# Two 16-head attention phases of a two-layer transformer kernel run as one stream of eight batches

**Profiler page.** How to read it: one execution, slowest core, us unless ns; L and a number is a source line. 1 busy time by engine, 2 the same in 40 slices (tenths; PEclk the granted TensorE clock), 3 DMA queues, 4 the chain that set the end, 5 groups by cost and what they waited for, 6 DMA issues and landing times. The chain is left out here.

```text
span 2828.1 us, 43540 instructions
## 1 busy us (share of the span) xinstructions
PE 2522.1 (89%) x14016; PEld 1613.5 (57%) x14016; DVE 1780.2 (63%) x4213; ACT 1221.6 (43%) x3441; POOL 830.4 (29%) x1252
## 2 busy tenths in 40 slices
PE   5589999999999999994399999839999999599997
PEld 3255666666666666643255556426555554488886
DVE  3468877887788778783367777825677876221222
ACT  1134444444444444552166656623656655111111
POOL 0044444444444444430034443402333333000000
PEclk8799999999999999996699999967999996799999
DMA  7512222222222222223311211241012112621110
GB/s 297 191 64 83 75 91 76 98 76 90 76 98 76 91 76 76 76 75 116 112 42 42 78 67 61 76 151 44 24 57 91 54 49 68 265 106 61 64 64 34
DMA packets 103218, 248.13 MB, mean 88 GB/s; under 512 B 19944, under 2 KB 24040, under 8 KB 98192
## 3 DMA queue, kind: packets, MB, share of 16 engines
q1 hardware_dynamic: 102912, 245.23, 24.1%
q10 hardware_dynamic: 80, 0.08, 0.0%
HBM read 165.00 MB, written 84.49 MB: 88 GB/s over the span
## 5 line engine op out<-in xcount | busy, mean ns | idle before, releaser
L333 POOL TENSOR_SCALAR gqa_w<-gqa_w,gqa_rs 128x128 f32<-128x128 f32 (+3 forms) x512 | 327.7, 646 | 671.9 <-DVE gqa_rs L288 671.3
L320 ACT ACTIVATE gqa_w<-bank,gqa_nmax 128x128 f32<-128x128 f32 (+3 forms) x512 | 270.0, 527 | 526.9 <-DVE gqa_nmax L275 526.1
L275 DVE TENSOR_REDUCE gqa_nmax<-bank 128x1 f32<-128x128 f32 (+3 forms) x512 | 246.8, 484 | 188.6 <-PE bank L229 187.6
L333 POOL TENSOR_SCALAR rec_w<-rec_w,rec_rs 128x128 f32<-128x128 f32 (+3 forms) x256 | 176.6, 701 | 321.2 <-DVE rec_rs L288 321.1
L808 PE MATMUL bank<-mlp_h,mlp_w 128*128 128x512 f32 (+1 forms) x1056 | 249.0, 393 | 23.1 <-DMA mlp_w<-w_work 22.2
L333 POOL TENSOR_SCALAR mha_w<-mha_w,mha_rs 128x512 f32<-128x512 f32 (+3 forms) x256 | 171.2, 680 | 327.9 <-DVE mha_rs L288 327.9
L808 PEld LDWEIGHTS bank<-mlp_h,mlp_w 128*128 128x128 f32 (+1 forms) x1056 | 197.5, 187 | 68.2 <-issue 23.8
L240 PE MATMUL bank<-all_ident,gqa_w 128*128 128x128 f32 x1280 | 233.3, 285 | 3.3 <-POOL gqa_w L333 2.3
L1147 PE MATMUL bank<-gqa_wo,gqa_ot 128*128 128x512 f32 x768 | 225.5, 418 | 9.7 <-ACT gqa_raw_kv L515 6.2
L1147 PE MATMUL bank<-gqa_wq,gqa_h 128*128 128x512 f32 x768 | 212.2, 414 | 23.2 <-DVE gqa_wq L1042 22.9
L225 PE MATMUL bank<-gqa_kt,gqa_qt 64*128 64x128 f32 (+3 forms) x1024 | 228.6, 483 | 3.0 <-ACT gqa_w L320 2.1
(11 more groups left out here) (227 smaller groups left out, 4916.5 us busy)
## 6 DMA issues: line engine op xcount, KB each, us to landing
gqa_h<-h_work SPq DMA_DIRECT2D x16, 2048.0 KB, 8.0
mlp_w<-w_work SPq DMA_DIRECT2D x11, 1536.0 KB, 25.7
gqa_x<-x_work SPq DMA_DIRECT2D x16, 1024.0 KB, 5.3
x_work<-gqa_x SPq DMA_DIRECT2D x16, 1024.0 KB, 4.6
mlp_h<-h_work SPq DMA_DIRECT2D x5, 2048.0 KB, 10.5
w_work<-gqa_lut_w SPq DMA_DIRECT2D x16, 528.0 KB, 3.1
h_work<-start_ln_hh SPq DMA_DIRECT2D x16, 512.0 KB, 3.5
h_work<-gqa_ln_hh SPq DMA_DIRECT2D x16, 512.0 KB, 3.1
```

Of the source, the lines that this page charges most:

```text
L275: dve.tensor_reduce(self.nmax[:, u % self.SMALL:u % self.SMALL + 1], self.scores(u)[:, 0:n * P], AX, ALU.max, negate=True).then_inc(self.s ...
L320: act.activation(self.w[:, u % self.WR, 0:n * P], self.scores(u)[:, 0:n * P], ACT.Exp, bias=self.nmax[:, k:k + 1], accum_out=self.sums[:, ...
L333: pool.tensor_scalar(w, w, self.rs[:, k:k + 1], 1.0, ALU.mult, ALU.mult).then_inc(self.s_norm, 1)
```

**Old kernel.**

- median of 3 executions: 2834.56 us (2827.69 to 2836.75)
- profiled execution: 2829.9 us, span in the trace 2828.1 us
- TensorE busy: 2522.1 us, 89% of the span
- VectorE busy: 1780.2 us, 63%
- ScalarE busy: 1221.6 us, 43%
- GpSimd busy: 830.4 us, 29%

**Task.**

```python
x = x + ga * _L0_attn_ref(h, ...)             # 32 heads, grouped keys
h = _layernorm(x, axis=-1) * (1 + cb) + sb
x = x + gb * _L0_ffn_ref(h, Wa, Wp, w_std, w_rec)   # 16 heads of 32, mask tril, weights scaled first
mod = (_silu(L1_c) @ L1_wmod)...
h = _layernorm(x, axis=-1) * (1 + ca) + sa
x = x + ga * _L1_attn_ref(h, Wq, Wk, Wv, Wo)        # 16 heads of 32, mask triu(.., 1)
h = _layernorm(x, axis=-1) * (1 + cb) + sb
x = x + gb * _L1_ffn_ref(h, lut, gate_idx, up_idx, down_idx)   # weights = lut[idx]
...
# _L1_attn_ref
q, k, v = x @ Wq, x @ Wk, x @ Wv              # each split into 16 heads
logits = jnp.einsum('bhqd,bhkd->bhqk', q, k) * scale
attn = jax.nn.softmax(jnp.where(mask, logits, mask_value), axis=-1)
out = jnp.einsum('bhqk,bhkd->bhqd', attn, v)  # heads joined again
return out @ Wo
```

**Change tried.** The two calls become one call with eight batches (NB = 2 * B): batches 0 to 3 are those of rec, 4 to 7 those of mha. Mask, order of the tiles and placement now depend on the unit. There is no block end, no clearing and no refill between batch 3 and batch 4. The weights of batches 4 to 7 are loaded within the iterations of batches 3 and 4, into buffers that are free for a while (the layer norm's output buffer, the two slots of v), and split in 16 pieces at named steps. The columns of scale and shift of all eight batches are loaded at the start.

```diff
--- before.py
+++ after.py
-        self.bank, self.hd, self.lower, self.ring = bank, hd, lower, pt_ring
-        self.ident, self.ident_b, self.mask, self.last_col, self.row_fix = consts
+        self.bank, self.hd, self.ring = bank, hd, pt_ring
+        self.ident, self.ident_b, self.mask_lower, self.mask_upper, self.last_col, self.row_fix = consts
...
+        self.lower_units = lower_its * self.units
...
+    def lower(self, u):
+        return u < self.lower_units
...
-        return (0, i + 1) if self.lower else (i, TT - i)
+        return (0, i + 1) if self.lower(u) else (i, TT - i)
...
-            pe.matmul(self.scores(v)[:, diag * P:(diag + 1) * P], self.ident_b[:, :], self.mask[:, :],
+            pe.matmul(self.scores(v)[:, diag * P:(diag + 1) * P], self.ident_b[:, :],
+                      (self.mask_lower if self.lower(v) else self.mask_upper)[:, :],
...
-def build_mha(nc, c, bank, consts, lower, weights, lookup, h_dram, x_dram, mod_dram, which, next_norm):
+def build_heads(nc, c, bank, consts, rec_srcs, mha_srcs, lookup, h_dram, x_dram, gate_row, next_norm):
...
+    NB = 2 * B
...
-    fl = Flow(c, bank, B, NH, HD, lower, 4, 6, (1, 3, 4), consts, 6)
+    fl = Flow(c, bank, NB, NH, HD, B, 4, 6, (1, 3, 4), consts, 6)
     res = Gated(c)
     lk = Lookup(c, *lookup)
-    norm = NormFlow(c, [bank[fl.VALUES]] * KT, ident, res.x, res.x, res.tmp, *next_norm)
+    norm = NormFlow(c, [bank[fl.VALUES]] * KT, ident, res.x, res.x, res.tmp, *next_norm, rows=NB)
...
+    NEXT_Q, NEXT_K, NEXT_V, NEXT_O = 8, 15, 24, 26
+    NEXT_AT = {(B - 1, NEXT_Q + k): k for k in range(KT)}
+    NEXT_AT.update({(B - 1, NEXT_K + k): KT + k for k in range(KT)})
+    NEXT_AT.update({(B - 1, NEXT_V + k): 2 * KT + k for k in range(KT)})
+    NEXT_AT.update({(B, NEXT_O + k): 3 * KT + k for k in range(KT)})
...
-    ld = weights(c, wqkv, wo, fl.pt, v[:, 1, :, :])
-    its = range(-1, B + 1)
+    ld = RecycledWeights(rec_srcs, c, wqkv, wo, fl.pt, v[:, 1, :, :])
+    nx = NextWeights(mha_srcs, c, wqkv, wo, norm.hh[:, :, :, :].rearrange("p s z n -> p (s z) n").bitcast(F32),
+                     v[:, B % 2, :, :], v[:, (B + 1) % 2, :, :])
+    its = range(-1, NB + 1)
     def steps(it):
-        return range(PARTS * JOBS.index(("q", 0)), STEPS) if it < 0 else range(STEPS if it < B else TAIL)
+        return range(PARTS * JOBS.index(("q", 0)), STEPS) if it < 0 else range(STEPS if it < NB else TAIL)
     with nc.Block() as block:
         @block.sync
         def _(sp):
             ld.sp(sp, 0)
-            sp.dma_start(h[:, :, :, :].bitcast(F32), h_dram[0]).then_inc(s_h, 16)
+            sp.dma_start(h[:, :, :, :].bitcast(F32), h_dram(0)).then_inc(s_h, 16)
             ld.sp(sp, 1)
             lk.sp_start(sp)
-            res.sp_load(sp, 0, x_dram[0], mod_dram[0, which * D:(which + 1) * D])
+            res.sp_load(sp, 0, x_dram[0], gate_row(0))
             norm.sp_start(sp)
-            for it in range(B + 1):
+            for it in range(NB + 1):
                 r = it - 1
-                if it < B:
+                if it < NB:
                     lk.sp_load(sp, it * PIECES)
-                if it + 1 < B:
+                if it == B - 1:
+                    norm.stored(sp, r - 1)
+                    nx.sp(sp, 0)
+                if it + 1 >= B and it + 1 < NB:
+                    norm.stored(sp, it + 1 - B)
+                if it + 1 < NB:
                     hold(sp, s_pj, projected(it, "k", 3), fl.s_tick)
-                    sp.dma_start(h[:, :, :, :].bitcast(F32), h_dram[it + 1]).then_inc(s_h, 16)
+                    sp.dma_start(h[:, :, :, :].bitcast(F32), h_dram(it + 1)).then_inc(s_h, 16)
+                if it == B - 1:
+                    hold(sp, fl.s_pv, it * fl.groups, fl.s_tick)
+                    nx.sp(sp, 1)
+                    hold(sp, nx.s_lo, KT, fl.s_tick)
+                    nx.sp(sp, 2)
+                if it == B:
+                    hold(sp, fl.s_pv, it * fl.groups, fl.s_tick)
+                    nx.sp(sp, 3)
...
+                    if n == 0 and b in (B, B + 1):
+                        act.wait_ge(nx.s_lo, 2 * KT if b == B else 4 * KT)
...
-            act.wait_ge(norm.s_cols, 16 * B)
+            act.wait_ge(norm.s_cols, 16 * NB)
...
+                    if it == B - 1 and s == SHIFT_AT[0]:
+                        act.wait_ge(nx.s_lo, 3 * KT)
...
+                    if (it, s) in NEXT_AT:
+                        n = NEXT_AT[it, s]
+                        if n == 0:
+                            act.wait_ge(s_pj, projected(it, "q", 3))
+                        if n == KT:
+                            act.wait_ge(s_pj, projected(it, "k", 3))
+                        if n == 3 * KT:
+                            act.wait_ge(res.s_y, TT * B)
+                        nx.act(act, n)
...
-                    if it < B and not lower:
+                    if (it, s - 1) in NEXT_AT:
+                        nx.dve(dve, NEXT_AT[it, s - 1])
+                    if B <= it < NB:
...
+                    if b == B and n == 0:
+                        nx.pe(pe, kind)
...
+class NextWeights:
+    def __init__(self, srcs, c, wqkv, wo, room_a, room_b, room_o):
         self.srcs = srcs
-        self.s_raw = [c.sem(f"wraw{n}") for n in range(4)]
-        self.s_hi, self.s_lo = c.sem("whi"), c.sem("wlo")
-        self.raw = [room[:, n * KT * D:(n + 1) * KT * D].rearrange("p (k n) -> p k n", k=KT) for n in range(3)] + [room_o]
+        self.s_raw = [c.sem(f"nraw{n}") for n in range(4)]
+        self.s_hi, self.s_lo = c.sem("nhi"), c.sem("nlo")
+        self.raw = [room_a, room_b, room_a, room_o]
         self.dst = [wqkv[:, :, :, n * D:(n + 1) * D] for n in range(3)] + [wo[:, :, :, :]]
-    def sp(self, sp, part):
-        for n, w in list(enumerate(self.srcs))[part:1 + 3 * part]:
-            sp.dma_start(self.raw[n], w.rearrange("(k p) n -> p k n", p=P)).then_inc(self.s_raw[n], 16)
-    def act(self, act):
-        for n in range(4):
+    def sp(self, sp, n):
+        sp.dma_start(self.raw[n], self.srcs[n].rearrange("(k p) n -> p k n", p=P)).then_inc(self.s_raw[n], 16)
+    def act(self, act, piece):
+        n, k = divmod(piece, KT)
+        if k == 0:
             act.wait_ge(self.s_raw[n], 16)
-            act.activation(self.dst[n][:, 0, :, :], self.raw[n], ACT.Copy).then_inc(self.s_hi, 1)
-        act.wait_ge(self.s_lo, 4)
-    def dve(self, dve):
-        for n in range(4):
-            dve.wait_ge(self.s_hi, n + 1)
-            dve.tensor_tensor(self.dst[n][:, 1, :, :], self.raw[n], self.dst[n][:, 0, :, :].bitcast(F32),
-                              ALU.subtract).then_inc(self.s_lo, 1)
+        act.activation(self.dst[n][:, 0, k, :], self.raw[n][:, k, :], ACT.Copy).then_inc(self.s_hi, 1)
+    def dve(self, dve, piece):
+        n, k = divmod(piece, KT)
+        dve.wait_ge(self.s_hi, piece + 1)
+        dve.tensor_tensor(self.dst[n][:, 1, k, :], self.raw[n][:, k, :], self.dst[n][:, 0, k, :].bitcast(F32),
+                          ALU.subtract).then_inc(self.s_lo, 1)
     def pe(self, pe, kind):
-        pe.wait_ge(self.s_lo, "qkv".index(kind) + 1)
+        pe.wait_ge(self.s_lo, ("qkvo".index(kind) + 1) * KT)
...
-        phase("rec", build_mha, bank, lower, True,
-              lambda *a: RecycledWeights((A["Wa"], A["Wp"], A["w_std"], A["w_rec"]), *a),
-              (A["lut"], A["idx"], w_pieces, N_PIECES // 2),
-              h2_d, x_d, mod_d[0], 5, (row(1), 0, lambda b: h_d[b]))
-        phase("mha", build_mha, bank, upper, False,
-              lambda *a: PlainWeights((A["Wq"], A["Wk"], A["Wv"], A["Wo"]), *a),
-              (A["lut"], A["idx"], w_pieces, N_PIECES * 3 // 4),
-              h_d, x_d, mod_d[1], 2, (row(1), 3, lambda b: h2_d[b]))
+        phase("mha", build_heads, bank, consts, (A["Wa"], A["Wp"], A["w_std"], A["w_rec"]),
+              (A["Wq"], A["Wk"], A["Wv"], A["Wo"]), (A["lut"], A["idx"], w_pieces, N_PIECES // 2),
+              lambda r: h2_d[r] if r < B else h_d[r - B], x_d, gate_row,
+              (norm_row, 0, lambda r: h_d[r] if r < B else h2_d[r - B]))
```

More of the change, by code:

```diff
@@ L138, with __init__ @@
     PAIR = 5 * S
-    def __init__(self, c, bank, its, heads, hd, lower, lag, pt_ring, act_takes, consts, w_ring):
+    def __init__(self, c, bank, its, heads, hd, lower_its, lag, pt_ring, act_takes, consts, w_ring):
         self.LAG = lag
@@ L181, in act_taken @@
     def act_taken(self, u):
-        per = [sum(self.by_act(v) for v in range(n)) for n in range(2 * TT + 1)]
-        full, rest = divmod(u + 1, 2 * TT)
-        return full * per[-1] + per[rest]
+        first = u // (2 * TT) * 2 * TT
+        per = sum(self.by_act(v) for v in range(first, first + 2 * TT))
+        return first // (2 * TT) * per + sum(self.by_act(v) for v in range(first, u + 1))
     def turned_out(self, eng, u):
@@ L198, in place @@
         row = h % self.ring // 2 * self.PAIR
-        if self.lower:
+        if self.lower(h * TT):
             return row + (j * S + i * P if h % 2 == 0 else (TT - j) * S + (i - j) * P)
```

(122 more changed lines are left out.)

**Outcome.** New time over old: 0.975, so faster.

| | before | after |
|---|---|---|
| median | 2832.9 us (4 executions, 2827.69 to 2836.75) | 2760.65 us (4 executions, 2758.35 to 2767.22) |
| ratio | | 0.975, 95% interval 0.9726 to 0.9773 |
| profiled execution | 2829.9 us | 2767.22 us |

A forecast was written before the change was run, and what follows sets the result against it. TensorE was taken to set the pace, busy 108.5 of 109 us per full iteration. From 2834.6 us, less 88.4 for the seam, plus 6 for splits and waits, came 2752 us, range 2744 to 2766.

The forecast's parts named there:

- the gain is read from one landmark to the next: Across the seam, first output product in batch 3 to mha's second iteration: 309.4 us less 221.0 gives back 88.4 us.
- the second of the two intervals: In the stream, two full iterations lie between the landmarks; both were taken from rec, together 221.0 us.
- The price of the splits: 16 pieces moved into the attention: about 3 us for q and k, perhaps 3 us for others and late waits.
- the mechanism named in the prediction: Pieces of q and k fall where VectorE is busy 18.3 of 20 us, so TensorE should wait about 3 us.
- The rival of a stall: A stream weight load waits for its buffer, stopping all engines: 109 us lost, about 2855 us; given little, slower 0.02.
- The phases ahead and behind: Outside the seam, the phases before and after it were to stay as they are.

**Why the prediction was right, and where its sum missed.**

**The cause of the gain.** Between the first scores of the last causal batch and those of the second batch of the other mask the kernel took 309.5 us before and 234.9 after. With the weights of the second phase taken out of both kernels it is 299.6 against 227.3 us. So 72.3 of the 74.6 us are the drain of the pipeline, the block end and the refill, which the stream doesn't have (the fall of the median, also 72.3 us, has the same digits by chance; without those weights the medians differ by 70.4). The three weren't priced apart. 38.5 us of it are the same 1410 products being busy for longer, at a mean granted clock of 0.83 in place of 1.00, and 33.8 are idle time. Small products whose result nobody reads, put where TensorE was idle at the seam, lifted the clock there from 0.50 to 0.75 and won nothing (310.7 us). They left the low clock in the work on both sides mostly as it was, so how much of the 38.5 us a better clock alone would give back stays open. The weights are nearly a wash: at the block's end they cost 309.5 - 299.6 = 9.9 us, in the stream 234.9 - 227.3 = 7.6 (by the medians 14.6 and 9.9). Their place in the stream is worth 2.3 us, or 4.7 by the medians; what it does is to make the stream possible.

**That the gain is read from one landmark to the next.** Right. The prediction took one point that each iteration has, the first output product, and compared two intervals of it across the seam with two in full flow. This counts everything at once: the thin iteration of the last batch, which has no projections of a next batch beside it, the drain, the wait, the projections alone, and the work that has to be done in any case. A sum of the idle waits would have missed here: 55.5 us of idle time before, while 74.6 were won. TensorE did the same 1410 matmuls in 254.0 us before and 227.7 after, at a mean granted clock of 0.85 and 0.99. The thin iteration of the last causal batch shows where part of that lies. It had 120 projection matmuls fewer beside it, some 27 us of work (24 of them in a row took 5.44 us from start to start), but took 103.3 us to its last scores where a full one takes 110.5, at a clock of 0.91. So 27 us of work less gave back 7 at most.

**The step that failed: the second of the two intervals.** The prediction took both from causal batches, 110.5 us. The second one is a batch of the other mask, and those take 115.2 us, in the kernel before as well, where two of them lay in the trace, with starts of the output product at 2063.6, 2178.8 and 2294.0 us. That is 4.7 us of the miss. Without the sum of v over the batch and its 32 small products such a batch took 112.5 us, so 2.7 us of it are that sum. The rest shows as idle time (3.3 us against 0.5) and is put down to the order of tiles, longest first, which was argued and not tried alone.

**The price of the splits.** The prediction gave 6 us for the splits and the waits in the stream: 3 for the pieces of q and k, 3 for the others and for late waits. That was about right for the splits. Measured were 7.6 us for the loads and splits together, of which 1.4 are a dip of the clock in the profiled execution (3 us long, in the fourth causal batch, batch 3, which took 117.9 us; with the sum of v left out of the later batches, the same work in batch 3 took 116.5 us and had no dip). That leaves 6.2. What had no term was the turn from one mask to the other: 1.6 us (227.3 us without weights against 110.5 + 115.2), of which 1.0 lie in the last four of the batch's 64 steps. Three stretches of the changed kernel's fourth causal batch, eight steps each, with the pieces of q, of k and of v; then the same steps of the third, without pieces (stretch, length, busy time of PE, PEld, DVE, ACT and POOL, granted clock, share of DMA and its GB/s):

```profile
1763.80:1779.60 15.80, 15.22 (x80) 9.40 (x79) 15.25 (x35) 9.96 (x30) 6.01 (x8) 1.00 0.69 256
1779.60:1796.00 16.40, 15.25 (x98) 8.01 (x98) 15.82 (x38) 8.56 (x25) 7.88 (x8) 1.00 0.00 1
1796.00:1810.50 14.50, 13.68 (x65) 8.21 (x64) 11.97 (x34) 10.83 (x30) 7.04 (x9) 0.88 0.36 129
...
1653.20:1667.20 14.00, 14.00 (x81) 9.19 (x79) 13.38 (x32) 7.54 (x24) 5.81 (x8) 1.00 0.34 140
1667.20:1682.10 14.90, 14.80 (x99) 7.85 (x98) 13.45 (x33) 7.03 (x22) 6.92 (x8) 1.00 0.00 1
1682.10:1694.70 12.60, 12.28 (x72) 7.81 (x71) 9.48 (x32) 8.88 (x26) 6.47 (x9) 1.00 0.42 149
```

VectorE, 13.4 of 14.0 us before the pieces, becomes 15.3 of 15.8 and 15.8 of 16.4, and TensorE waits: 1.8 and 1.5 us, the 3 us of the prediction. The pieces of v fall where VectorE had been busy for 9.5 of 12.6 us and still cost 1.7 (14.3 us for these steps in the execution without the dip). Those of the output weights, a batch later, cost 1.2. With VectorE's low halves left out and everything else kept the fourth batch took 112.0 us, so the mechanism named in the prediction is shown, at about the price it gave.

One size in it was too small and mattered little. The pieces were sized as a quarter of a whole split, 0.57 us on VectorE and 0.48 on ScalarE; a quarter's work took 0.69 and 0.63 us, from the tile's rows after:

```profile
L1544 DVE TENSOR_TENSOR mha_wqkv<-mha_ln_hh,mha_wqkv x8: 668/688/1073, 1765.1 to 1803.3; 128x512 fp32r<-128x512 f32 x8
...
L1539 ACT ACTIVATE mha_wqkv<-mha_ln_hh x8: 627/630/652, 1764.5 to 1802.6; 128x512 fp32r<-128x512 f32 x8
```

The Trainium skill, "Perfetto Trace Analysis", section "Optimizing Scalar/DVE Operations", says that each instruction carries a data access cost of about 60 ns on VectorE and 93 ns on ScalarE from SBUF, and that the profiled length holds about twice that. The trace agrees for ScalarE and lies a third higher for VectorE: 1.909 us for 2048 columns and 0.630 for 512 leave 0.20 us that don't depend on size, against 0.19 for twice 93 ns; 2.284 and 0.688 leave 0.16, against 0.12.

**The rival of a stall.** The prediction gave little chance to a weight load that waits for its buffer and stops the queues for most of a batch. No such wait is in the trace: in batch 3 TensorE is idle for 2.6 us in all.

**The phases ahead and behind.** Right within the noise: the median fell by 72.3 us and the seam by 74.6. The spans of the two profiled executions differ by less, 62.6 us, and the one after is the longest of its four. The changed kernel was 9.5 us behind at the first output product of the first phase, some 5 of them from the first batch, where the clock was low for 24 us in place of 14.

The sum as measured, then: 309.4 - (110.5 + 115.2) = 83.7 us from the landmarks with the right period, less 6.2 for the splits, 1.4 for the dip of the clock and 1.6 for the turn, is 74.5. The prediction said 88.4 less 6, 82.4. The miss of 7.9 is 4.7 for the period, 1.6 for the turn, 1.4 for the dip and 0.2 for the splits. The sizes below 2 us come from one profiled execution of each kernel; the third causal batch, which no change touches, took 110.5 or 110.6 us in four of them.

**What to carry to other kernels.**

Where two phases of one shape follow each other, the price of the seam isn't the longest wait in it. Measure it from one point of the steady iteration to the same point two iterations on, on both sides of the seam, and take the period of each side from its own batches. A wait of 31.8 us for the weights was worth 9.9 us when the weights were taken away, as TensorE then waited 18.6 us for the load of the activations; the drained and refilled pipeline, with the block end and the low clock in it, was worth 72. Look also for what changes only once at the seam, here the mask: it cost 1.6 us. And price small pieces by an instruction of their own size.

**What the runs showed of the hardware.**

Small products on TensorE in the idle stretch between the phases brought the granted clock there from 0.50, which is 1.2 GHz, to a mean of 0.75. The Trainium skill, "TensorE: Matmul & The Clock Gate", Part 1, says that the slow clock is what an idle engine gets and that activity lifts it; for this gap the trace agrees. But a higher clock was worth nothing as long as the engine's next real work waited for others: the stretch took 310.7 us with the fill and 309.5 without.

The clock was also low for spells in which TensorE was busy. In the thin iteration of the last causal batch in the kernel before it was busy for 94.3 of 103.3 us at a mean clock of 0.91, while full iterations, 110.1 of 110.6 us busy, had 1.00. In the first iteration of the second phase it was busy for 3.3 of 5 us, and the 18 us behind that, busy almost throughout, ran at 0.50:

```profile
1955.00:1960.00 5.00, 3.31 (x11) 1.43 (x10) 5.00 (x11) 2.55 (x10) 2.53 (x4) 0.81 0.82 351
1960.00:1978.00 18.00, 17.69 (x67) 9.54 (x66) 13.85 (x35) 8.88 (x28) 8.44 (x10) 0.50 0.01 2
```

In the stream batches 3 and 4 keep 0.99 and 1.00.
